# Interleaved attention instructions and a feed forward with four channel tiles side by side for each token

**Profile.** One profiled execution on the slowest core, in us unless ns is written; L12 is line 12 of the kernel. 1 busy time (PEld: TensorE's weight loads), 2 busy tenths in 40 slices (PEclk: granted clock), 3 DMA queues, 4 the chain that ended last, 5 costly groups with the idle time before them and its releaser, 6 DMA issues.

```text
span 2311.2 us, 30938 instructions; the slowest of 8 cores (2291.4 to 2311.2 us)
## 1 busy us (share of the span) xinstructions
PE 1692.9 (73%) x8304; PEld 760.0 (33%) x8450; DVE 1546.5 (67%) x2016; ACT 984.6 (43%) x1653; POOL 495.4 (21%) x495
## 2 busy tenths in 40 slices
PE   4399338678778888888888878653758867967856
PEld 2144103233333434444443433221323323423322
DVE  6034338677777777777777774587577778678772
ACT  0012216556567777777777766100332222312300
POOL 2000011111114655555555551221000000000000
PEclk9699759788789999999999998876878989978967
DMA  9848963556558778787878874644100102103121
GB/s 160 174 134 208 255 153 93 131 138 127 131 127 180 160 160 176 180 165 168 167 172 183 165 153 80 198 137 133 54 1 19 37 19 101 37 10 110 32 106 55
DMA packets 263500, 287.91 MB, mean 125 GB/s; under 512 B 168297, under 2 KB 213354, under 8 KB 262826
## 3 DMA queue, kind: packets, MB, share of 16 engines
q1 hardware_dynamic: 233258, 239.78, 41.4%
q0 software_dynamic: 30080, 46.15, 10.9%
HBM read 200.59 MB, written 76.09 MB: 120 GB/s over the span
## 4 chain that ended last, share of the span: by engine, by line
PE 46%; DVE 22%; issue 12%; DMA 8%; SPq 6%; ACT 6%; DVEq 1%; ACTq 0%; POOL 0%; POOLq 0%
PE pss L595 9%; PE pss L575 7%; PE pss L1187 6%; DMA wst<-w_in 5%; PE pss L1204 5%; PE psm L618 4%; PE psc L618 4%; DVE mxc L761 4%; PE pss L426 3%; DVE acc L1328 2%; ACT pt L693 2%; SPq L294 2%; PE psc L1204 2%; DVE h L1306 2%; PE pss L600 1%
## 5 line engine op out<-in xcount | busy, mean ns | idle before, releaser
L693 ACT ACTIVATE pt<-pss 128x512 bf16<-128x512 f32 x1024 | 563.6, 595 | 276.9 <-PE pss L595 163.0
L761 DVE TENSOR_REDUCE mxc<-pss 128x1 f32<-128x1024 f32 x512 | 618.4, 1217 | 68.7 <-PE pss L575 65.5
L595 PE MATMUL pss<-qm,kb 128*128 128x512 bf16 x976 | 364.1, 397 | 138.3 <-ACT pt L693 76.5
L575 PE MATMUL pss<-kb,qm 128*128 128x512 bf16 x988 | 330.7, 404 | 25.1 <-DVE mxc L761 23.2
L1187 PE MATMUL pss<-xqt,w1q 128*128 128x512 bf16 x995 | 257.4, 417 | 104.7 <-DVE h L1306 102.3
L1254 ACT ACTIVATE h<-pss,cb,cw 128x512 f32<-128x512 f32 x128 | 98.7, 777 | 418.8 <-PE pss L1187 360.1
L1204 PE MATMUL pss<-w2s,xq 128*128 128x512 fp8e4 x768 | 219.0, 396 | 21.6 <-DVE y L1376 13.0
L760 DVE COPY sraw<-pss 128x192 f32<-128x192 f32 (+1 forms) x288 | 95.2, 331 | 198.7 <-PE pss L580 101.4
L595 PEld LDWEIGHTS pss<-qm,kb 128*128 128x128 bf16 x1024 | 100.7, 100 | 343.6 <-issue 302.0
L618 PE MATMUL psm<-pt,vb 128*128 128x512 bf16 (+3 forms) x694 | 207.7, 346 | 5.5 <-DVE qt L801 4.5
L618 PE MATMUL psc<-pt,vb 128*128 128x512 bf16 (+2 forms) x687 | 206.2, 348 | 4.5 <-DVE qt L801 2.9
(11 more groups left out here) (159 smaller groups left out, 2209.7 us busy)
## 6 DMA issues: line engine op xcount, KB each, us to landing
wst<-w_in SPq DMA_DIRECT2D x128, 512.0 KB, 6.0
kb<-k_d SPq DMA_DIRECT2D x64, 256.0 KB, 4.1
w2s<-w2q_d SPq DMA_DIRECT2D x32, 512.0 KB, 3.6
f_d<-fbuf POOLq DMA_DIRECT2D x64, 192.0 KB, 4.2
cbuf<-f_d POOLq DMA_DIRECT2D x64, 192.0 KB, 3.8
u_d<-pw SPq DMA_DIRECT2D x64, 192.0 KB, 5.1
xr<-x_in SPq DMA_DIRECT2D x16, 512.0 KB, 3.7
x_d<-xr SPq DMA_DIRECT2D x16, 512.0 KB, 2.6
```

The costliest lines, as they stand in the source:

```text
L575: x = e.matmul(o[:, h * 512:h * 512 + 512], self.qm[:, q:q + 128], self.kb[:, self.kbt(m, hp) + c0:self.kbt(m, hp) + c0 + 512], start=True ...
L595: x = e.matmul(o, self.kb[:, kt:kt + 128], self.qm[:, q:q + 512], start=True, stop=not near)
L693: e.activation(self.pt[:, x % NPT * 512:x % NPT * 512 + 512], self.p2(k), AF.Exp).then_inc(s["p2_act"], 1)
L761: e.reduce_max(self.mxc[:, c:c + 1], self.pss[g % 2][:, :], axis=AX).then_inc(s["mx"], 1)
```

**Timings so far.**

- time, median of 3 (lowest to highest): 2321.38 us (2318.25 to 2385.31)
- span of the profiled execution, slowest core (all cores): 2311.2 us (2291.4 to 2311.2)
- PE, DVE, ACT, POOL busy: 1692.9, 1546.5, 984.6, 495.4 us
- chain that ended last: PE 46%, DVE 22%, issue 12%, DMA 8%, SPq 6%, ACT 6%
- 350 to 1420 us: attention: 988 exponentials of 128x512, 496 reductions of 128x1024
- 1600 to 2311 us: the feed forward
- last 112 us: f2 of the last block and the end, PE busy 69.3 us

**Reference program.**

```python
def attn(x, Wq, Wk, Wv, Wo, b_o, rel_k_emb, rel_v_emb):   # B 8, S 2048, D 1024, 16 heads of 64
    rel_idx = jnp.clip(pos[None, :] - pos[:, None], -32, 32) + 32
    scores = (einsum('bihd,bjhd->bhij', Q, K) + einsum('bihd,ijd->bhij', Q, rel_k_emb[rel_idx])) / 8
    a = softmax(scores)
    ctx = einsum('bhij,bjhd->bihd', a, V) + einsum('bhij,ijd->bihd', a, rel_v_emb[rel_idx])
    return ctx.reshape(B, S, D) @ Wo.T + b_o

def act_quant(x):                      # per token, over all channels
    scale = 127.0 / jnp.clip(jnp.max(jnp.abs(x), axis=-1, keepdims=True), 1e-05)
    return jnp.clip(jnp.round(x * scale), -128, 127) / scale

def ffn(x, w1, conv_w, conv_b, w2):    # 4096 hidden channels, ternary weights
    h = einsum('bsd,hd->bsh', act_quant(x), weight_quant(w1))
    h = silu(depthwise_conv1d(h, conv_w, conv_b))      # three taps along the tokens
    return einsum('bsd,hd->bsh', act_quant(h), weight_quant(w2))

x = layernorm(x + attn(x)); x = layernorm(x + ffn(x))
```

**Change tried.** In attention the two heads of a step are taken apart: s2 of one head, half of p1, av of that head, then the same for the other head. The f, m and weight sum matmuls move behind both.
In the feed forward, h2 holds four channel tiles interleaved: element (tile c, token t) lies at 4t + c floats, so a channel tile is read and written with a stride of 16 bytes, and the four values that the maximum is taken over are adjacent. VectorE's quantization becomes one multiplication with an int16 output in a ring of four buffers; ScalarE copies it to bf16. The final scaling of a normalized row moves from VectorE to ScalarE. The first four f2 chunks go at even steps j, the other four at the end of the block, around the transposition of the maxima and the scales. The first quarter of the quantization goes at the block's end. The last half of the last block's f2 runs by token tile from a separately loaded buffer, and each token tile is finished on its own.

```diff
         top[:] = RB, RC
         self.xqt = at("xqt", KC * S, BF16)
+        top[:] = RB, RC
+        self.w2l = at("w2l", 4 * 4096, FP8)
...
+        top[:] = RF, RF + 8192
+        self.q16 = at("q16", 4 * 1024, I16)
...
-    def pe_p1(self, e, g):
+    def pe_p1(self, e, g, h):          # one half, h, of the former loop; the second half signals p1
...
-    def pe_av(self, e, a):
+    def pe_av(self, e, a, hp):         # one head, hp, of the former loop
...
         for g in range(NG + 3):
-            if g < NG:
-                self.pe_s2(e, g, 0)
-                self.pe_s2(e, g, 1)
+            for hp in range(2):
+                if g < NG:
+                    self.pe_s2(e, g, hp)
                 if g + LEAD < NG:
-                    self.pe_p1(e, g + LEAD)
-                if self.f_at(g):
-                    self.pe_f(e, g // 16 + 3, g % 16 - 9)
-                if self.m_at(g):
-                    self.pe_m(e, g // 16 + 1)
-                if self.w_at(g):
-                    self.pe_wsum(e)
-            for a in self.av_items(g):
-                self.pe_av(e, a)
+                    self.pe_p1(e, g + LEAD, hp)
+                for a in self.av_items(g):
+                    self.pe_av(e, a, hp)
+            if self.f_at(g):
+                self.pe_f(e, g // 16 + 3, g % 16 - 9)
+            if self.m_at(g):
+                self.pe_m(e, g // 16 + 1)
+            if self.w_at(g):
+                self.pe_wsum(e)
...
             for q in range(8 * b + 3, 8 * b + 11):
-                if q < 32:
+                if q < 28:
                     self.sp_w2(e, q)
+            if b == 3:
+                e.wait_ge(s["f1"], 4 * HC)
+                for i in range(4):
+                    e.dma_start(out=self.w2l[:, i * 4096:(i + 1) * 4096],
+                                in_=self.w2q_d[:, (4 + i) * 4096:(5 + i) * 4096]).then_inc(s["w2l_in"], 16)
...
+    def pe_f2_last(self, e):
+        s = self.sem
+        e.wait_ge(s["w2l_in"], 64)
+        for tl in range(4):
+            e.wait_ge(s["ev"], 24 + tl + 1)
+            for hc in range(HC):
+                m = e.matmul(self.f2bank(tl), self.xq2[:, hc * 512 + tl * 128: hc * 512 + tl * 128 + 128],
+                             self.w2l[:, hc * 512:hc * 512 + 512], start=(hc == 0), stop=(hc == HC - 1))
+            m.then_inc(s["f2"], 1)
...
-                if b:
-                    self.pe_f2(e, b - 1, j)
-            if b < 4:
-                self.pe_scale2(e, b)
+                if b and j % 2 == 0:
+                    self.pe_f2(e, b - 1, j // 2)
+            if b == 4:
+                self.pe_f2_last(e)
+                continue
+            if b:
+                self.pe_f2(e, b - 1, 4)
+                self.pe_f2(e, b - 1, 5)
+            self.pe_amax(e, b)
+            if b:
+                self.pe_f2(e, b - 1, 6)
+            self.pe_scale2(e, b)
+            if b:
+                self.pe_f2(e, b - 1, 7)
+
+    def hv(self, hc, t0, t1):
+        return bass.AP(self.h2, hc // 4 * 2048 + hc % 4 + 4 * t0, [[HC * 512, 128], [4, t1 - t0]])
...
-        e.activation(self.h2[:, hc * 512:(hc + 1) * 512], self.f1bank(f), AF.Identity,
+        e.activation(self.hv(hc, 0, 512), self.f1bank(f), AF.Identity,
                      bias=self.cb[:, hc:hc + 1], scale=self.cw[:, HC + hc:HC + hc + 1]).then_inc(s["id"], 1)
...
+    def act_quant2(self, e, b, j):
+        s = self.sem
+        if b:
+            e.wait_ge(s["f2"], 8 * (b - 1) + 4 + j + 1)
+        for i in range(4):
+            hc = 8 * j + 2 * i
+            k = (HC * b + hc) // 2
+            e.wait_ge(s["qm"], 2 * k + 2)
+            e.activation(self.xq2[:, hc * 512:(hc + 2) * 512], self.q16[:, k % 4 * 1024:k % 4 * 1024 + 1024],
+                         AF.Copy).then_inc(s["q"], 2)
...
+    def act_norm2(self, e, b):
+        s, n2 = self.sem, self.n2s
+        e.wait_ge(s["n2"], 13 * b + 9)
+        for tl in range(4):
+            y = self.y[:, tl * D:(tl + 1) * D]
+            e.activation(y, y, AF.Identity, bias=n2[:, 2 * tl:2 * tl + 1],
+                         scale=n2[:, 12 + tl:13 + tl]).then_inc(s["n2"], 1)
...
                     if tap == 0:
-                        o, i0 = h[:, hc * 512 + 1:hc * 512 + 512], ps[:, 0:511]
+                        o, i0 = self.hv(hc, 1, 512), ps[:, 0:511]
...
                     else:
-                        o, i0 = h[:, hc * 512:hc * 512 + 511], ps[:, 1:512]
+                        o, i0 = self.hv(hc, 0, 511), ps[:, 1:512]
...
     def dve_absmax(self, e, b, j):
-        h = self.h2[:, j * 2048:(j + 1) * 2048].rearrange("p (c t) -> p t c", t=512)
+        h = self.h2[:, j * 2048:(j + 1) * 2048].rearrange("p (t c) -> p t c", c=4)
...
-                if st == 0:
-                    e.tensor_mul(h.rearrange("p (c t) -> p c t", t=512), h.rearrange("p (c t) -> p c t", t=512),
-                                 bass.AP(self.psm, 0, [[512, 128], [0, 2], [1, 512]])).then_inc(s["qm"], 2)
-                else:
-                    e.wait_ge(s["qm"], k + 2)
-                    e.tensor_scalar(self.xq2[:, hc * 512:(hc + 2) * 512], h, RND_C, RND_C, ALU.add,
-                                    ALU.subtract).then_inc(s["q"], 2)
+            h = bass.AP(self.h2, hc // 4 * 2048 + hc % 4, [[HC * 512, 128], [1, 2], [4, 512]])
+            if k >= 4:
+                e.wait_ge(s["q"], 2 * (k - 3))
+            e.tensor_mul(self.q16[:, k % 4 * 1024:k % 4 * 1024 + 1024].rearrange("p (c t) -> p c t", t=512),
+                         h,
+                         bass.AP(self.psm, 0, [[512, 128], [0, 2], [1, 512]])).then_inc(s["qm"], 2)
...
         for b in range(5):
             for j in range(8):
-                if b and j < 4:
-                    self.dve_quant2(e, b - 1, j)
                 if b >= 2 and j == 0:
                     self.dve_out(e, b - 2, 1)
-                    self.dve_stats2(e, b - 2)
-                if b >= 2 and j == 2:
-                    self.dve_norm2(e, b - 2)
-                if b and j == 4:
+                if b and j == 7:
                     self.dve_out(e, b - 1, 0)
                 if b < 4:
                     self.dve_conv(e, b, j)
-                    if j:
-                        self.dve_absmax(e, b, j - 1)
+                if b and j < 3:
+                    self.dve_quant2(e, b - 1, j + 1)
+                if b < 4 and j:
+                    self.dve_absmax(e, b, j - 1)
+                if b >= 2 and j == 1:
+                    self.dve_stats2(e, b - 2)
+                if b >= 2 and j == 3:
+                    self.dve_norm2(e, b - 2)
             if b < 4:
                 self.dve_absmax(e, b, 7)
                 self.dve_scale2(e, b)
-        self.dve_out(e, 3, 1)
-        self.dve_stats2(e, 3)
-        self.dve_norm2(e, 3)
+                self.dve_quant2(e, b, 0)
+        for tl in range(4):
+            self.dve_last(e, tl)
```

More of the change, by code:

```diff
@@ L9 @@
 FP8 = mybir.dt.float8e4
+I16 = mybir.dt.int16
 AF = mybir.ActivationFunctionType
@@ L562, in pe_p1 @@
         tt = 4 * b + t
-        if j == 0:
+        if j == 0 and h == 0:
             e.wait_ge(s["kb_in%d" % (m % 3)], 32 * (m // 3 + 1))
             e.wait_ge(s["c_skew%d" % (m % 2)], 32 * (m // 2 + 1))
-        if g >= 2:
+        if g >= 2 and h == 0:
             e.wait_ge(s["mx"], g - 1)
@@ L570, in pe_p1 @@
         q = self.qmt(m, hp) + t * 128
[L571 to L582, removed]
+        c0 = cc * 1024 + h * 512
+        lo_c, hi_c = max(lo, c0), min(hi, c0 + 512)
+        o = self.pss[g % 2]
+        x = e.matmul(o[:, h * 512:h * 512 + 512], self.qm[:, q:q + 128],
+                     self.kb[:, self.kbt(m, hp) + c0:self.kbt(m, hp) + c0 + 512],
+                     start=True, stop=lo_c >= hi_c)
+        if lo_c < hi_c:
+            cb = m % 2 * CBW + 96 + (hp * 4 + t) * CB + lo_c - (128 * tt - 32)
+            x = e.matmul(o[:, lo_c - cc * 1024:hi_c - cc * 1024], self.ident[:, :],
+                         self.cbuf[:, cb:cb + hi_c - lo_c], start=False, stop=True)
+        if h == 1:
+            x.then_inc(s["p1"], 1)
     def pe_s2(self, e, g, hp):
@@ L608, in pe_av @@
         u = self.order(b)[i]
[L609 to L620, removed]
+        if i == 0 and hp == 0:
+            e.wait_ge(s["vb_in%d" % (n % 2)], 64 * (n // 2 + 1))
+        if i == 0 and n:
+            e.wait_ge(s["nrm"], 2 * n - 1 + hp)
+        e.wait_ge(s["p2_act"], self.k_s[a, hp] + 1)
+        pt = (2 * a + hp) % NPT * 512
+        for j, (t0, t1, slot) in enumerate(self.av_parts(b, u)):
+            vt = (n % 2 * 22 + slot) * WIN + hp * 64
+            x = e.matmul(self.av(hp)[:, t0 * 128:t1 * 128], self.vb[:, vt:vt + 128],
+                         self.pt[:, pt + t0 * 128:pt + t1 * 128], start=(i == 0 and j == 0), stop=False)
+        x.then_inc(s["av"], 1)
     def pe_u(self, e, n):
@@ L643, in pe_attention @@
                 self.pe_f(e, m, q)
[L644 to L648, removed]
+        for g in range(LEAD):
+            self.pe_p1(e, g, 0)
+            self.pe_p1(e, g, 1)
```

(102 more changed lines are left out.)

2 lines of the change are left out of this document (1 added, 1 removed).

**Effect.** Change in run time: +4.7%.

The changed kernel takes 2428.73 us (median of 4, lowest 2422.66) against 2320.85 us before: ratio 1.0467, 95% interval 1.0446 to 1.0488. It is 4.7% slower, some 108 us.

A forecast was written before the change was run, and what follows sets the result against it. The prediction saw no engine full in attention, the loss being alternation of ACT and PE, and VectorE and TensorE sharing the feed forward's limit. Sum: 2321 - 55 (attention) - 60 (feed forward) = 2206 us, between 2135 and 2280.

The forecast's parts named there:

- 60 gained were forecast: Feed forward: about 60 us less, from a better order, with DVE's busy time hardly changed.
- 55 gained were forecast: Attention: heads taken in turn give ACT work at even distances; about 55 us gained over its 1070 us.
- the strided taps and multiplications pay only part of the price: Feed forward, VectorE: 16-byte strides cost an estimated 0.2 us per tap and 0.35 us per multiplication, 74 us together.
- the term of the sum: Feed forward, VectorE: the 74 us put down for strided access in 256 tap additions and 64 multiplications.
- The maxima: Feed forward, VectorE: 32 maxima shorten from 3663 ns to 2.4 us each, 40 us less in all.
- the removed rounding passes: Feed forward, VectorE: 64 rounding passes go, 39.8 us of DVE.
- hardly changes: Feed forward: DVE's busy time stays about equal, since the strides' 74 us offset the removed passes and shorter maxima.
- the fill at the block's end: Feed forward: f2 chunks fill the wait for maxima and scales, about 8 us for each of four blocks.
- the finer end: Last 112 us, PE busy 69: finer quantization and the end by token tile save some 30 us.
- the strongest opposite case: Strides cost 118 us, VectorE limits every step, feed forward gains nothing, attention 20 us: 2300 us; within 2%: chance 0.13.
- 104 us of mutual waiting: Attention, 700 to 1200 us: ACT waits 68 us, PE 36; half overlaps, half of the remainder returns, 26 us there.

**Why the prediction was wrong.**

The forecast was 2206 us, 2135 to 2280, faster with 0.83; the kernel takes 2428.7 us and is 4.7% slower. The main cause of the outcome is the 16-byte stride at which a channel tile is read and written in h2. With the adjacent layout put back and everything else of the change kept, the kernel takes 2321.6 us, 0.3% over the kernel before; with the strided layout alone in the kernel before it takes 2431.8 us against 2313.2. Of the 223 us between forecast and result some 150 are the feed forward's (60 gained were forecast, 92 were lost) and some 70 attention's (55 gained were forecast, 17 are lost by its interleaving alone).

- **The step that failed: that the strided taps and multiplications pay only part of the price that the maximum paid.** The prediction saw that the maximum cost 1.8 ns per element because its four values lay far apart, and that the change moves this price to 256 taps and 64 multiplications. It then gave them 0.2 and 0.35 us each, 74 us together, with no row behind the discount. Measured: 0.386 us on each tap (744 to 1130 ns) and 0.76 us on each multiplication (1211 to 1975 ns), 99 + 49 = 148 us, some 0.75 ns for each element: not part of what an element of the maximum had paid, 0.67 ns (3663 to 2286 ns for 2048), but somewhat more. It is twice the term of the sum. The maxima gave back 44 us and the removed rounding passes 40, as forecast. VectorE's busy time rose from 1546.5 to 1604.8 us where "hardly changes" was said.
- **What it left out: ScalarE writes with the stride too.** The scaling went from 777 to 1255 ns, 128 times, 61 us. It stands between TensorE's bank and the taps, with three banks in turn, so it lengthens a chain: TensorE's wait for taps went from 102 to 184.5 us. How much of the loss is ScalarE's is open: between the adjacent and the strided layout lie about 100 us, VectorE's own work grew by 148 - 44 = 104 us, and no run strides one engine alone.
- **Savings were counted that the path did not give back.** The removed rounding passes (40 us), the fill at the block's end (32) and the finer end (30) were put at 102 us together. With the adjacent layout, which keeps all three and drops the price of the stride and the shorter maxima, the feed forward from its first scaling to the end takes 673.1 us against 684.3 before: 11 us. This is also why the strongest opposite case, which had 118 us for the strides on VectorE, came out at 2300 and not near 2430: it let them cancel these savings, and still gave attention a gain of 20. In the best order tried with the adjacent layout, one f2 chunk in each step, the gain is an estimated 22 us, if the loss of the interleaved attention is simply taken out (0.9979 / 1.0074 = 0.9906 of the kernel before). In the blocks, ScalarE's copies stand ahead of SiLU in its queue and wait for VectorE's multiplications, and VectorE's maximum then waits for SiLU. In the trace of the kernel with the adjacent layout this is seen directly (start, duration, and in brackets the idle time before and its releaser):

```profile
2123.42 4.61 DVE L1429 TENSOR_TENSOR q<-h,psm 128x1024 int16<-128x1024 f32 x4
...
2124.74 4.45 ACT L1308 ACTIVATE xq<-q 128x1024 bf16<-128x1024 int16 x4 [3.69 <-DVE q L1429]
...
2129.09 1.89 ACT L1298 ACTIVATE h<-h 128x2048 f32<-128x2048 f32 x1
...
2131.16 3.66 DVE L1397 TENSOR_REDUCE acc<-h 128x512 f32<-128x2048 f32 x1 [3.12 <-ACT h L1298]
```

  Such waits recur: VectorE sits idle 21.4 us for SiLU in that kernel, 2.7 us before the change. That ScalarE's queue is the reason is read from the traces and was not tried by itself.
- **The fill at the block's end was forecast at about 8 us for each of four blocks, gained.** Only three blocks have f2 chunks of a block before to fill with, and over all four TensorE had waited 30 us for the maxima and 9 for the scales. With the adjacent layout, the f2 chunks put back to one in each step made the kernel some 12 us faster (1.0032 to 0.9979 of the kernel before). The new places take 17 us from TensorE's wait for the maxima (30 to 13 us) and add 34 us to its wait for taps (98 to 132 us), since a step without f2 has less to cover the chain of bank, scaling and taps. Some 6 of the 12 us may be something else that this run changed: one w2 chunk more was loaded ahead of the stores, and TensorE's one wait for w2 near the end fell from 18.7 to 12.8 us.
- **The end by token tile was right in kind and at most half in size, where 30 us were expected.** From the last scaling of the feed forward to the end of the span (core 4) it took 124.5 us before and 110.1 us with the adjacent layout and one f2 chunk in each step: 14 us. With the adjacent layout and the new places it is 117.7 us, with the last chunks of the block before among them, and in the changed kernel itself 126.5: no gain. What holds the end was overlooked. The load of the last shared w2 chunk stands in the DMA queue behind the stores of the third block's rows, and these wait for their normalization. The chain that ended last, in the kernel with the adjacent layout and the new places (start and duration, us):

```profile
2248.38 1.06 ACT xq L1308
...
2255.08 4.64 ACT y L1343 x4
2259.79 4.21 DMA out<-y
2264.47 8.22 DMA w2s<-w2q_d
2272.93 1.44 PE pss L1213 x3
```

  TensorE sits idle there for 18.7 us, and 25.8 us in the changed kernel, where the strided multiplications stand in the same chain; before the change it was 4.9 us. The final scaling of the rows, which the change moved to ScalarE behind its copies, is a piece of this chain. Loading that chunk ahead of the stores was not tried by itself.
- **Attention was forecast at 55 us gained; the interleaving alone costs 17 us (1.0074).** The forecast was that 104 us of mutual waiting in 700 to 1200 us would overlap. It had read one of two lines of ScalarE's wait for the scores: with the other the wait was 114 us, and with the interleaving alone it is 98, while TensorE's wait for ScalarE rose from 36 to 48. So one side lost nearly what the other gained. Three things that the sum ignored were measured: exponentials taken singly overlap less (991 keep ScalarE busy 581 us, where 1007 took 554), the granted clock fell from 0.98 to 0.95, and the f, m and weight sum matmuls went behind av. That last move alone, without interleaving, cost 33 us, with 54 us of TensorE's wait for a bank to be copied out, 4 us before. How the 17 us of the interleaved kernel divide among these is open.

The Trainium skill bears on the main cause, in "SBUF — State Buffer", section "Door 1: The DMA port swizzle": SBUF has 16-byte lines, and it takes at least two hits in a line to hide the access. The three layouts agree with it: at 4 bytes between elements and at 8 bytes (two hits in a line) a tap takes 744 and 746 ns, at 16 bytes (one hit) 1130 ns. The same paragraph puts the reach of a free stride at four fp32; a stride of four fp32 is what was measured here as not free, and the measurement decides.

**What to carry to other kernels.**

A layout that makes one pass cheap is paid by all the other passes over the same data: count them with the per-element price that the trace already shows for the bad pass, in full, on every engine that touches the tile, the chain's own first. That price is a first figure and no constant: here it was 0.67 ns for the maximum, 0.75 for taps and multiplications, 0.41 for the rounding pass and 0.93 for ScalarE's scaling. Before choosing how many tiles lie side by side, try the smallest number: two by two gave the maximum all of its gain (3679 to 2286 ns) and cost the others next to nothing, and the same kernel went from 4.7% slower to 1.3% faster than before (one execution). Work taken off an engine pays only where that engine ends the wait; work put into another engine's queue can hold up what stands behind it, and a load behind a store in the DMA queue waits for all that the store waits for.

**What the runs showed of the hardware.**

- VectorE on fp32 in SBUF: at a stride of 16 bytes 0.75 ns more for each element (511 elements 744 to 1130 ns; 1024 elements 1213 to 1975 ns), whether the strided tile is only read or read and written; at 8 bytes nothing (746 and 1213 ns). A 128x1024 pass from fp32 to bf16 went from 683 to 1106 ns with a 16-byte stride on its input, 0.41 ns for each element.
- ScalarE pays as well for an output with a 16-byte stride: 777 to 1255 ns for 512 elements, 808 ns at 8 bytes.
- A maximum over four values ran at its full rate with only pairs adjacent: 2286 ns for 2048 elements with two here and two 4 KB away, the same as with all four adjacent, 3663 with none.
- An int16 output in place of fp32 left the multiplication's time as it was (1211 and 1213 ns).
- Two exponentials of 128x512 in a row overlap on ScalarE: 595 ns for one, 1.08 us for the pair.
